# Attention: value products turned by VectorE in 32x32 blocks in place of TensorE, the output's low parts formed on GpSimd

### What does this kernel compute?

```python
x = x + _L0_attn_ref(_layernorm(x), ...)     # rotary
x = x + _L0_xattn_ref(_layernorm(x), ...)
x = x + _L0_ffn_ref(_layernorm(x), ...)
x = x + _L1_attn_ref(_layernorm(x), ...)     # plain
x = x + _L1_xattn_ref(_layernorm(x), ...)    # context and mask
x = x + _L1_ffn_ref(_layernorm(x), ...)
# each of the three, per sequence:
scores = jnp.einsum('bhqd,bhkd->bhqk', q, k) / math.sqrt(Hd)
probs = jax.nn.softmax(scores, axis=-1)
out = jnp.einsum('bhqk,bhkd->bhqd', probs, v)
out = out.transpose(0, 2, 1, 3).reshape(B, L, D)
return out @ Wout + bout
```

### Which lines change?

The value products are written into `AV` in another order of columns, so that turning each 32x32 block gives token rows directly (`values_of`; the rows of the output weights and of the value bias are arranged to match, `o_rows`). VectorE turns them out of PSUM into SBUF (`turn_values`), inverts and divides there (`invert`, `divide`), and turns the result back in 32x32 blocks in SBUF (`turn_back`). TensorE's two sets of transposes and ScalarE's copy of the raw products are gone. ScalarE takes the high part from SBUF, and GpSimd the low part (`out_low`). The order of the work is arranged anew: `output` runs in two halves, one a sequence, `keys` in two halves, and ScalarE's `out_high` stands elsewhere.

```diff
-    av_raw = sb("av_raw", [P, NQ * P])
-    inv_den = sb("inv_den", [P, H, 1])
-    o_tok = sb("o_tok", [P, H, DH])
+    av_rows = sb("av_rows", [P, H, 2 * DH])
+    o_rows = sb("o_rows", [P, H, DH])
+    o_cols = [sb(f"o_cols{i}", [P, KC, P]) for i in range(PAIR)]
...
-    def heads():
-        return AV[:, 0:D].rearrange("p (c t) -> p c t", c=KC)
+    def denominators():
+        return AV[:, 0:H].rearrange("p (h e) -> p h e", e=1)
+
+    def values_of(j):
+        return AV[:].rearrange("p (c n i q) -> p c n i q", c=KC, n=NR, i=NQ // KC)[:, j // KC, :, j % KC, :]
... GpSimd
+            def out_low(B, b):
+                pool.wait_ge(ohi_ok, B + 1)
+                pool.tensor_tensor(o_lo[:, b], o_cols[b][:], f32(o_hi[:, b]), ALU.subtract).then_inc(olo_ok, 1)
+
             def half(G, b, parity):
+                if b == 0 and inside(G - 1):
+                    out_low((G - 1) * PAIR + 1, 1)
+                if b == 1 and inside(G):
+                    out_low(G * PAIR, 0)
                 if b == 0 and inside(G) and at(G)[0].vo_bias:
                     add_bias(G)
                 if rope and b == 1 and inside(G + 1):
                     low_k(G + 1, 1 - parity)
... ScalarE
-            def raw_heads(B):
-                act.wait_ge(av_full, B * NQ + NQ)
-                at_least(act, turned, B)
-                act.activation(av_raw[:], AV[:], ACT.Copy).then_inc(raw_ok, 1)
...
-                act.activation(o_hi[:, b], heads(), ACT.Copy).then_inc(ohi_ok, 1)
+                act.activation(o_hi[:, b], o_cols[b][:], ACT.Copy).then_inc(ohi_ok, 1)
...
+                piece(G, 1)
                 if inside(G - 1):
                     out_high((G - 1) * PAIR + 1, G - 1, 1)
-                piece(G, 1)
...
+                piece(G, 5)
                 if inside(G):
                     out_high(G * PAIR, G, 0)
-                piece(G, 5)
... VectorE
-            def normalise(B):
-                dve.wait_ge(turned, B + 1)
-                rows = AV[:].rearrange("p (h e) -> p h e", h=H)
-                dve.reciprocal(inv_den[:], rows[:, :, DH:DH + 1]).then_inc(inv_ok, 1)
-                at_least(dve, back, B)
+            def turn_values(B):
+                dve.wait_ge(av_full, B * NQ + NQ)
+                dve.transpose(av_rows[:].rearrange("p h e -> p (h e)"), AV[:]).then_inc(av_turned, 1)
+
+            def invert(B):
+                dve.wait_ge(av_turned, B + 1)
+                dve.reciprocal(denominators(), av_rows[:, :, DH:DH + 1]).then_inc(inv_ok, 1)
+
+            def divide(B):
                 dve.wait_ge(inv_ok, B + 1)
-                dve.tensor_tensor(o_tok[:], rows[:, :, 0:DH], inv_den[:].to_broadcast([P, H, DH]), ALU.mult).then_inc(otok_ok, 1)
-
-            def out_low(B, b):
-                dve.wait_ge(ohi_ok, B + 1)
-                dve.tensor_tensor(o_lo[:, b], heads(), f32(o_hi[:, b]), ALU.subtract).then_inc(olo_ok, 1)
+                dve.tensor_tensor(o_rows[:], av_rows[:, :, 0:DH], denominators().to_broadcast([P, H, DH]),
+                                  ALU.mult).then_inc(divided, 1)
+
+            def turn_back(B, b):
+                dve.wait_ge(divided, B + 1)
+                at_least(dve, olo_ok, B - 1)
+                dve.transpose(o_cols[b][:].rearrange("p c t -> p (c t)"),
+                              o_rows[:].rearrange("p h e -> p (h e)")).then_inc(back, 1)
...
                     max_step(G, b, 0)
                 if not isinstance(B, int) or 0 <= B < N * PAIR:
-                    out_low(B, seq)
+                    turn_back(B, seq)
                 if inside(G):
                     max_step(G, b, 1)
                     max_step(G, b, 2)
... TensorE
-                at_least(pe, olo_ok, G * PAIR + b)
+                at_least(pe, divided, G * PAIR + b)
                 for j in range(NQ):
                     pe.wait_ge(exp_ok, step(G, b, j) + 1)
                     for h in range(QH):
-                        last = pe.matmul(AV[32 * h:32 * h + 32, j * P:(j + 1) * P], v_pad[par][:, b, j * QH + h, :],
-                                         probs[:, b * NQ + j, h * P:(h + 1) * P], start=True, stop=True)
+                        last = pe.matmul(values_of(j)[32 * h:32 * h + 32], v_pad[par][:, b, j * QH + h, :],
+                                         probs[:, b * NQ + j, h * P:(h + 1) * P].rearrange("p (n q) -> p n q", n=NR),
+                                         start=True, stop=True)
...
-            def turn(B):
-                pe.wait_ge(raw_ok, B + 1)
-                for r in range(NQ):
-                    last = pe.transpose(AV[:, r * P:(r + 1) * P], av_raw[:, r * P:(r + 1) * P], ident[:])
-                last.then_inc(turned, 1)
-
-            def turn_back(B):
-                pe.wait_ge(otok_ok, B + 1)
-                for c in range(KC):
-                    last = pe.transpose(AV[:, c * P:(c + 1) * P],
-                                        o_tok[:, c * H // KC:(c + 1) * H // KC, :].rearrange("p h e -> p (h e)"), ident[:])
-                last.then_inc(back, 1)
...
                     turn_maxima(G, 1)
-                    turn(G * PAIR)
                 piece(G, 4)
+                if inside(G - 1):
+                    output(G - 1, 0)
                 if inside(G):
                     shift_scores(G, 1)
...
                 if inside(G - 1):
-                    output(G - 1)
+                    output(G - 1, 1)
+                if inside(G + 2):
+                    keys(G + 2, parity, 0)
                 if inside(G + 1):
                     maximum_scores(G + 1, 0)
-                if inside(G):
-                    turn_back(G * PAIR)
                 piece(G, 6)
                 if inside(G + 2):
-                    keys(G + 2, parity)
+                    keys(G + 2, parity, 1)
```

More of the change, by code:

```diff
@@ L704, in attention_stage @@
     s1_full, max_ok, s2_full, exp_ok, av_full = (sem(n) for n in ("s1_full", "max_ok", "s2_full", "exp_ok", "av_full"))
-    raw_ok, turned, inv_ok, otok_ok, back, ohi_ok, olo_ok = (
-        sem(n) for n in ("raw_ok", "turned", "inv_ok", "otok_ok", "back", "ohi_ok", "olo_ok"))
+    av_turned, inv_ok, divided, back, ohi_ok, olo_ok = (
+        sem(n) for n in ("av_turned", "inv_ok", "divided", "back", "ohi_ok", "olo_ok"))
     k_free = k_taken if rope else klo_ok
@@ L897, in high_k @@
             def high_k(w, par):
-                act.wait_ge(k_taken if rope else k_full, w + 1)
+                act.wait_ge(*((k_taken, w + 1) if rope else (k_full, (w + 1) * KC)))
                 at_least(act, s2_full, (w - 1) * STEPS)
@@ L945, in first_half @@
                 odd = 1 - parity
-                if inside(G - 1):
-                    raw_heads((G - 1) * PAIR + 1)
                 piece(G, 0)
@@ L995, in second_half @@
                 odd = 1 - parity
-                if inside(G):
-                    raw_heads(G * PAIR)
                 piece(G, 4)
@@ L1144, in scaled_key @@
             def scaled_key(w):
-                dve.wait_ge(k_full, w + 1)
+                dve.wait_ge(k_full, (w + 1) * KC)
                 at_least(dve, klo_ok, w)
@@ L1217, in first_half @@
                     max_step(G, 0, NQ - 1)
+                if inside(G - 1):
+                    turn_values((G - 1) * PAIR + 1)
                 piece(G, 0)
@@ L1235, in first_half @@
                     else:
+                        low_k(G + 1, odd)
                         low_q(G + 1, odd, 0)
-                        low_k(G + 1, odd)
                         low_q(G + 1, odd, 1)
+                if inside(G - 1):
+                    invert((G - 1) * PAIR + 1)
                 for n in range(1 + next_two):
@@ L1242, in first_half @@
                         next_norm.dve_moments(dve, n)
-                if inside(G - 1):
-                    normalise((G - 1) * PAIR + 1)
                 piece(G, 1)
@@ L1256, in first_half @@
                         moments_of(2)
+                if inside(G - 1):
+                    divide((G - 1) * PAIR + 1)
                 if last_of(G):
@@ L1269, in second_half @@
                     max_step(G, 1, NQ - 1)
-                if second is not None and at_first(G, NG - 2):
-                    value_bias(S1[NQ - 1])
+                    turn_values(G * PAIR)
                 piece(G, 4)
@@ L1280, in second_half @@
                     scaled_query(G + 2)
+                if second is not None and at_first(G, NG - 2):
+                    value_bias(S1[NQ - 1])
                 if x_dram is not None and at_first(G, -2):
                     normalise_x(1)
+                if inside(G):
+                    invert(G * PAIR)
                 early = inside(G + 2) and at(G + 2)[0].cross
@@ L1285, in second_half @@
                     normalise_x(G + 3)
-                if inside(G):
-                    normalise(G * PAIR)
                 if early and inside(G + 4):
@@ L1298, in second_half @@
                     moments_of(G + 4)
+                if inside(G):
+                    divide(G * PAIR)
```

(55 more changed lines are left out.)

### What does the profiler show before the change?

How to read it: one execution, slowest core, us unless ns; L and a number is a source line. 1 busy time by engine, 2 the same in 40 slices (tenths; PEclk the granted TensorE clock), 3 DMA queues, 4 the chain that set the end, 5 groups by cost and what they waited for, 6 DMA issues and landing times. The chain is left out here.

```text
span 1303.6 us, 42343 instructions
## 1 busy us (share of the span) xinstructions
PE 1250.7 (96%) x15962; PEld 1099.2 (84%) x15962; DVE 974.7 (75%) x2428; ACT 849.5 (65%) x1755; POOL 332.8 (26%) x450
## 2 busy tenths in 40 slices
PE   8999999899988999999899999999999999899997
PEld 8888888689978999999778888878887876689997
DVE  7788888556665555564798888888888888488885
ACT  4888888455554544554577777767777786365652
POOL 2233232032212221220100000011111111188884
PEclk9999999999998999999999999999999999899999
DMA  7000000041101000000201000000000000000000
GB/s 249 2 3 0 0 1 2 2 128 32 33 9 34 1 0 0 1 2 1 62 16 53 0 0 1 3 18 19 19 17 16 24 11 3 18 17 24 26 33 33
DMA packets 17192, 29.74 MB, mean 23 GB/s; under 512 B 3792, under 2 KB 8016, under 8 KB 16688
## 3 DMA queue, kind: packets, MB, share of 16 engines
q1 hardware_dynamic: 17072, 28.10, 6.6%
HBM read 23.90 MB, written 4.19 MB: 22 GB/s over the span
## 5 line engine op out<-in xcount | busy, mean ns | idle before, releaser
L1111 DVE TENSOR_REDUCE a_row_max<-a_S 128x4 bf16<-128x512 f32 x384 | 247.5, 683 | 26.9 <-PE a_S L1349 13.6
L187 POOL TENSOR_TENSOR all_var_eps<-all_moments,all_ln_eps 128x2 f32<-128x2 f32 x96 | 29.3, 305 | 715.3 <-DVE all_moments L182 707.8
L859 ACT ACTIVATE a_probs<-a_S 128x512 f32<-128x512 f32 x384 | 197.7, 608 | 1.9 <-PE a_S L1407 1.9
L1420 PE MATMUL a_AV<-a_probs,a_v_pad 128*32 128x128 f32 x3072 | 104.6, 277 | 6.9 <-issue 4.0
L864 ACT ACTIVATE a_av_raw<-a_AV 128x512 f32<-128x512 f32 x96 | 57.4, 598 | 70.7 <-PE a_AV L1420 70.7
L1341 PE MATMUL a_S<-a_qm_hi,all_odd_split 32*128 32x256 f32 x1536 | 94.5, 302 | 3.5 <-DVE a_row_max L1111 1.6
L1420 PEld LDWEIGHTS a_AV<-a_probs,a_v_pad 128*32 128x32 f32 x3072 | 78.7, 110 | 21.0 <-issue 6.9
L106 PE MATMUL c_OUT<-all_odd_split,c_h_hi 128*128 128x256 f32 x512 | 94.9, 283 | 0.9 <-DVE all_x_res L2076 0.9
L1341 PEld LDWEIGHTS a_S<-a_qm_hi,all_odd_split 32*128 32x128 f32 x1536 | 68.7, 183 | 24.2 <-issue 12.7
L2198 POOL TENSOR_TENSOR d_scaled_hid<-d_hid,all_odd_weights 128x512 f32<-128x512 f32 x64 | 81.4, 1293 | 7.3 <-ACT d_hid L2230 6.5
L106 PEld LDWEIGHTS c_OUT<-all_odd_split,c_h_hi 128*128 128x128 f32 x512 | 79.7, 189 | 1.0 <-issue 1.0
(11 more groups left out here) (311 smaller groups left out, 3772.2 us busy)
## 6 DMA issues: line engine op xcount, KB each, us to landing
all_cx<-in_ctx_turned SPq DMA_DIRECT2D x32, 256.0 KB, 2.7
out_x<-all_x_res SPq DMA_DIRECT2D x16, 256.0 KB, 2.0
all_x_res<-in_x SPq DMA_DIRECT2D x7, 512.0 KB, 8.1
b_routed_wi<-in_L_ffn_wi_W SPq DMA_DIRECT2D x1, 1024.0 KB, 5.1
b_routed_wo<-in_L_ffn_wo_W SPq DMA_DIRECT2D x1, 1024.0 KB, 8.0
all_even_weights<-in_L_ffn_W_fc SPq DMA_DIRECT2D x1, 1024.0 KB, 5.0
all_even_weights<-in_L_ffn_W_proj SPq DMA_DIRECT2D x1, 1024.0 KB, 6.8
a_a_raw<-in_L_attn_Wqkv SPq DMA_DIRECT2D x3, 256.0 KB, 3.3
```

Of the source, the lines that this page charges most:

```text
L859: act.activation(probs[:, b * NQ + j, :], S2[j][:], ACT.Exp, scale=DH ** -0.5).then_inc(exp_ok, 1)
L1111: dve.tensor_reduce(row_max[:, j, 0:QH], S1[j][:].rearrange("p (h k) -> p h k", h=QH), AXX, ALU.max).then_inc(max_ok, 1)
L1420: last = pe.matmul(AV[32 * h:32 * h + 32, j * P:(j + 1) * P], v_pad[par][:, b, j * QH + h, :], probs[:, b * NQ + j, h * P:(h + 1) * P], st ...
```

### What were the times without the change?

| what | us |
|---|---|
| time, median of 3 runs | 1302.76 (1299.67 to 1303.34) |
| span of the profiled execution | 1303.6 |
| TensorE (PE) busy | 1250.7 (96%) |
| TensorE weight loads (PEld) busy | 1099.2 (84%) |
| VectorE (DVE) busy | 974.7 (75%) |
| ScalarE (ACT) busy | 849.5 (65%) |
| GpSimd (POOL) busy | 332.8 (26%) |

### Faster or slower?

Slower: a run takes 3.0% more time than it did.

| | before | after |
|---|---|---|
| time, median of 5 runs, us | 1303.34 (1299.67 to 1305.29) | 1343.48 (1336.35 to 1344.78) |
| ratio, 95% interval | | 1.0302 (1.0276 to 1.0328) |
| span of the profiled execution, us | 1303.6 | 1334.5 |
| TensorE busy, us | 1250.7 | 1222.3 |
| VectorE busy, us | 974.7 | 1009.3 |

The kernel became 3.0% slower. The profiled execution of after took 1336.35 us, the shortest of its five, so the traces stand 31 us apart and the medians 40 us.

The account below looks back on a forecast made before the run. TensorE set the pace before at 14.3 us a group; VectorE was to become the bound at 13.75 us, 14.0 us with idle time. Saving 48 x 0.3 = 14 us gave 1289 us, between 1269 and 1308 us.

Parts of the forecast that it names:

- that wait eats TensorE's gain: Rotary layer: the key's low part, queued on GpSimd behind the output's, delays the scores, so no time is saved there.
- TensorE's gain: Removing TensorE's transposes, four turns into token rows and two back per sequence, saves about 1.25 us a group, 60 us in all.
- 0.3 us to all 48 groups: All attention groups: 14.3 us each becomes 14.0 us, with a little idle time for ordered waits, saving 14 us.
- VectorE as the new bound: Attention groups: VectorE gains two turns and loses the low part, going from 12.5 to 13.75 us busy a group.
- the strongest way to a slower kernel: 32x32 turns cost half as much again, or GpSimd's added work slows VectorE: 14.45 us a group, 1310 us in all.
- The other half of that case: GpSimd's added work slows VectorE, the alternative to dearer turns for reaching 14.45 us a group, 1310 us in all.
- The masked layer has the most room: Masked attention layer: said to have the most room of the layers; no separate size given.
- The work taken from ScalarE: Work removed from ScalarE by the change: worth nothing by itself.

### Why was the prediction wrong?

The forecast was 1289 us, with 1269 to 1308 as the range; the kernel took 1343.48 us, 3.0% more than before.

**The main cause: one order on GpSimd in the rotary layer.** The changed kernel has GpSimd form the output's low part ahead of the rotary keys' low part, and the first waits for VectorE's turn back of the output and ScalarE's copy of it. TensorE then waits 1.9 us in each group for the keys (15.2 us in eight groups), and its granted clock falls from 1.00 to 0.90. With only these two instructions exchanged the kernel took 1305.04 us, and the rotary layer 226.5 us in place of 262.9 (224.7 us before the change).

**The failed step: "that wait eats TensorE's gain", so that the rotary layer comes out even.** The prediction saw the queue on GpSimd, but did not price it: it set the wait equal to the 1.25 us that TensorE was to gain in each group. The layer became 38.2 us longer, 2.4 us a group. The key's low part could have been done 1.29 us after its high part; in the trace it ended 3.0 us after it (137.50 and 140.51 us), as the first row maximum, the turn back, ScalarE's copy and GpSimd's 0.73 us for the output came first. Most of these parts could be read before the change, and be set against the half projection and the value products that TensorE has left to do. Three costs came together, against one gain, and the runs part the layer's 38.2 us among them, for this order of mending:

| kernel | rotary layer, us | step |
|---|---|---|
| before | 224.7 | |
| changed, with the key first on GpSimd and the query first on VectorE | 215.8 | -8.9: the rest of the change, the turns moved to VectorE above all |
| changed, with the key first on GpSimd alone | 226.5 | +10.7: TensorE's output waits for the query's bank |
| changed, with idle matmuls of 1.6 us in TensorE's wait | 246.6 | +20.1: the wait for the key's low part, at full clock |
| changed | 262.9 | +16.3: the lower clock |

The query first alone, with the long wait left in, gave 13.3 us (one run). The 8.9 us hold one thing beside the turns: before, VectorE's query parts ran into a GpSimd addition, and one of the two took 1.58 us in place of 0.75 us in about every second group of this layer. In the changed kernel the addition comes later, and VectorE, which is 94% busy in the fastest variant, is spared that. No run parts the two.

**Other terms of the sum.** It gave 0.3 us to all 48 groups, the 16 rotary ones too, which by its own text gain nothing. And it took the masked layer's groups at the 14.3 us of the rotary ones; they took 15.6 us before. TensorE's gain was put at 1.25 us a group, 60 us in all; with the key first on GpSimd, and the mean clock at 0.987 as before, its busy time fell from 1250.7 to 1209.3 us, 0.9 us a group.

**The clock was no part of the forecast.** Before, TensorE had no waits in the steady rotary stretch (99.7% busy), and its granted clock was 1.00, the upper level of 2.4 GHz. After, it sat idle 1.9 us ahead of each group's first scores, and the clock averaged 0.90: part of the time it ran at 1.2 GHz. Idle matmuls that fill the wait, and leave the keys as late as they were, brought the clock back to 1.00 and the kernel from 1343.48 to 1327.83 us.

**A second new wait was missed.** On TensorE the output's first half now stands between the turn of the maxima and the shift of the scores. It needs the query's bank in PSUM, which VectorE empties only behind its new 0.70 us turn, so TensorE waits up to 0.8 us, and with it the shift and the exponentials. Taking the query first, on top of the mended GpSimd order, took the kernel from 1305.04 to 1295.56 us.

**VectorE as the new bound: right in one layer.** The turns were forecast at 0.68 and 0.38 us and measure 0.70 and 0.43 us, so the strongest way to a slower kernel, turns that cost half as much again, did not happen. (The prediction put that case at 14.45 us a group; half as much again on both turns of two sequences is 1.06 us on its 13.75, so 14.8.) The other half of that case, GpSimd's added work slowing VectorE, did not happen either: the query parts took 0.75 us each, and a row maximum 0.673 us after and 0.683 before. The plain layer is bound by VectorE as forecast, 96% busy; its groups fell by 0.7 us, to 13.5, where 14.0 was forecast, since VectorE's busy time grew by 0.6 us a group (12.4 to 13.0, by busy share times group) and not by 1.25. One reason is the price: instructions that follow each other closely on VectorE overlap in the profile, three row maxima of 0.67 us in 1.85 us, so that the length of one overstates what it adds. How much of the difference that is was not worked out. The Trainium skill, page "VectorE: DVE Perf Modes", section "The three transpose paths", says that VectorE turns separate 32x32 blocks, not a full 128x128 tile, and that its result goes to SBUF. The change is built on just that, and the trace has 128x512 values turned into SBUF in 0.70 us.

**"The masked layer has the most room": wrong.** It became 4.8 us longer, at 93% for TensorE (before, more than 99%) and 89% for VectorE. In 880 to 1040 us VectorE waited 14.5 us for TensorE's rough scores, and TensorE 4.4 us for VectorE's maxima: both have room, and each waits for the other. Which wait sets its 15.8 us a group was not isolated. Taking the query first did not help there: with the key first as well, that layer was 2.9 us longer than in the changed kernel.

**The work taken from ScalarE** was said to be worth nothing by itself. No run tests it alone.

### What carries over to other kernels?

When work moves to an idle engine, price its place in that engine's queue: write out the whole chain that the next instruction there now waits for, and compare it with the work that the bound engine has left. A mean share of 26% busy, as GpSimd had here, says nothing of it. And where the bound engine is TensorE at full clock, a new wait that comes back each round can cost more than its length: here 20 us of waiting brought 16 us of lower clock.

### What did the runs show of the hardware?

- With a wait of 1.9 us in each group of 17.2 us TensorE's granted clock was 0.90 as a mean; the same wait filled with idle matmuls, 1.60 us of them, left it at 1.00. With the key first on GpSimd, where TensorE's waits were of 0.6 us at most, it was 1.00 too. Filling also has a cost once it overruns: with 2.94 us of them the clock was 1.00 too, and the time as bad as without (1343.44 us).
- VectorE and GpSimd can hold each other up when both read SBUF. Two query parts on VectorE (two SBUF inputs each) and one 128x512 addition on GpSimd take 1.42 and 1.09 us apart, and 2.24 and 1.6 us when they overlap, in the kernel before as in the one with the low parts back on VectorE. The Trainium skill, page "SBUF — State Buffer", section "SBUF: two separate sides", says that the two share a port pair as an exclusive lock, so that the one that comes second is fully blocked while the first runs, and that a VectorE instruction with two SBUF inputs is among those that need it, against a GpSimd instruction that reads SBUF. The trace agrees: the first query part keeps its 0.74 us, and the addition, which starts during it, and the second query part, which starts during the addition, get longer by 0.5 and 0.8 us.
- GpSimd took 0.73 us for the 128x256 low part from SBUF, and VectorE 0.41 us for the same instruction.
